# Score matmuls of a sequence with the head group as the innermost loop

### What does this kernel compute?

```python
def _L0_attn_ref(x, ...):                    # x: 16 sequences x 512 rows x 128 channels, 16 heads of 8
    nrm = jnp.sqrt(jnp.sum(x * x, axis=-1, keepdims=True)) * C ** (-0.5)
    x_ = x / jnp.maximum(nrm, 1e-8) * rms_w
    q, k, v, ff = jnp.split(jnp.einsum('btc,oc->bto', x_, w_qkvff), [C, 2 * C, 3 * C], axis=-1)
    q = xpos_apply(q, downscale=False)
    k = xpos_apply(k, downscale=True)
...
    scores = jnp.einsum('bhtd,bhsd->bhts', q, k) * hd ** (-0.5)
    scores = scores * decay_mask(H, T)[None]
    y = jnp.einsum('bhts,bhsd->bhtd', scores, v)
...
    return x + ff_out + y                    # group norm, gate, projection and feed-forward left out here

xn = _layernorm(x, axis=-1)
s = _L0_attn_ref(xn, ...)
g = _silu(_L0_ffn_ref(xn, ...))              # 16 experts, 4 chosen per row, and a shared one
x = x + s * g
```

### What was edited?

The loops over the chunk and the three parts are now outside, and the loop over the head groups is innermost, so that four successive matmuls read four different groups of 32 partitions and write four different banks. The number of matmuls and their operands are as before, and so is the order of the three parts within one result. The semaphore that tells that a group's scores are done is now incremented by the last matmul of the group in the last round, so that all four increments come with the last four matmuls of the sequence; before, they came after each quarter.

```diff
-                for h in range(GROUPS):
-                    for n in range(CHUNKS):
-                        rows, cols = slice(32 * h, 32 * h + 32), slice(CHUNK * n, CHUNK * n + CHUNK)
-                        for i, (a, c) in enumerate(PARTS):
+                for n in range(CHUNKS):
+                    cols = slice(CHUNK * n, CHUNK * n + CHUNK)
+                    for i, (a, c) in enumerate(PARTS):
+                        for h in range(GROUPS):
+                            rows = slice(32 * h, 32 * h + 32)
                             last = nc.tensor.matmul(banks[:, h, cols], k_heads[rows, a, n * P:(n + 1) * P],
                                                     q_16[rows, c, cols], start=i == 0, stop=i == 2)
-                    last.then_inc(s_sc, 1)
+                            if n == CHUNKS - 1 and i == 2:
+                                last.then_inc(s_sc, 1)
```

### What does the profiler show before the change?

How to read it: one execution, slowest core, us unless ns; L and a number is a source line. 1 busy time by engine, 2 the same in 40 slices (tenths; PEclk the granted TensorE clock), 3 DMA queues, 4 the chain that set the end, 5 groups by cost and what they waited for, 6 DMA issues and landing times. The chain is left out here.

```text
span 762.9 us, 28921 instructions
## 1 busy us (share of the span) xinstructions
PE 649.4 (85%) x11249; PEld 532.1 (70%) x11249; DVE 528.8 (69%) x1407; ACT 477.8 (63%) x974; POOL 363.7 (48%) x284
## 2 busy tenths in 40 slices
PE   0086889988898888878998759999999999999997
PEld 0065767776777677766777547777777777777775
DVE  2859768767888787878878755666666666666663
ACT  1165644764576546754576556777777777777774
POOL 2132323432243323432343206777777777777775
PEclk9996866767777767786668659999999999999999
DMA  8400000000000000000000010101010011110011
GB/s 258 137 22 9 18 16 0 14 14 14 0 14 14 14 0 14 14 14 14 0 14 15 4 44 1 28 28 27 27 27 27 27 27 27 27 27 27 27 29 41
DMA packets 22847, 21.06 MB, mean 28 GB/s; under 512 B 1328, under 2 KB 18000, under 8 KB 22688
## 3 DMA queue, kind: packets, MB, share of 16 engines
q1 hardware_dynamic: 22032, 18.76, 8.0%
q10 hardware_dynamic: 576, 1.51, 0.7%
q0 software_dynamic: 208, 0.36, 0.1%
HBM read 12.24 MB, written 4.19 MB: 22 GB/s over the span
## 5 line engine op out<-in xcount | busy, mean ns | idle before, releaser
L1024 POOL TENSOR_TENSOR hidden_lo<-hidden,hidden_hi 128x512 fp32r<-128x512 f32 x160 | 205.8, 1294 | 84.6 <-ACT hidden_hi L1159 82.0
L1270 DVE TENSOR_TENSOR hidden<-act_out,banks 128x512 f32<-128x512 f32 x128 | 87.6, 685 | 74.8 <-POOL hidden_lo L1024 62.8
L1053 PE MATMUL banks<-x_t,late_w_hi 128*128 128x512 f32 x352 | 114.0, 405 | 4.6 <-DVE x_t L1214 4.6
L1159 ACT CAST hidden_hi<-hidden 128x512 fp32r<-128x512 f32 x160 | 98.2, 614 | 12.5 <-DVE hidden L1270 12.2
L1151 ACT ACTIVATE act_out<-banks 128x512 f32<-128x512 f32 x128 | 75.7, 592 | 37.3 <-PE banks L1053 37.2
L899 POOL TENSOR_TENSOR scratch<-scratch 128x512 f32<-128x512 f32 x16 | 20.5, 1278 | 143.8 <-PE banks L538 142.4
L516 PE MATMUL banks<-q,k_heads 32*128 32x32 f16 x3072 | 81.1, 183 | 9.0 <-DVE scratch L764 7.8
L516 PEld LDWEIGHTS banks<-q,k_heads 32*128 32x128 f16 x3072 | 79.3, 99 | 10.0 <-issue 9.6
L655 ACT COPY vexp<-scratch 32x128 f32<-32x128 f32 x256 | 75.4, 295 | 2.8
L1053 PEld LDWEIGHTS banks<-x_t,late_w_hi 128*128 128x128 f32 x352 | 64.9, 192 | 16.9 <-DVE late_w_lo L1209 4.7
L907 POOL TENSOR_TENSOR ff_lo<-scratch,ff_hi 128x512 fp32r<-128x512 f32 x32 | 51.1, 1615 | 45.8 <-ACT ff_hi L622 45.8
(11 more groups left out here) (161 smaller groups left out, 1485.6 us busy)
## 6 DMA issues: line engine op xcount, KB each, us to landing
xn_all<-scratch SPq DMA_DIRECT2D x16, 256.0 KB, 2.3
c_rows<-x SPq DMA_DIRECT2D x16, 256.0 KB, 2.9
out<-c_rows SPq DMA_DIRECT2D x16, 256.0 KB, 2.4
rope<-t_rope ACTq DMA_DIRECT2D x1, 1024.0 KB, 12.8
late_raw<-w_up SPq DMA_DIRECT2D x1, 704.0 KB, 8.5
late_raw<-w_down SPq DMA_DIRECT2D x1, 640.0 KB, 5.6
router_raw<-t_router SPq DMA_DIRECT2D x1, 512.0 KB, 3.5
skip_all<-w_up ACTq DMA_DIRECT2D x1, 320.0 KB, 5.0
```

Source lines behind the costliest of these rows:

```text
L1024: nc.gpsimd.tensor_tensor(hidden_lo[k % 5], hidden[k % 2], hidden_hi[k % 5].bitcast(F32), ALU.subtract).then_inc(s_lo, 1)
L1053: last = nc.tensor.matmul(out, weights[a][:, block * P:(block + 1) * P], rhs[c], start=i == 0, stop=i == 2)
L1159: nc.scalar.copy(hidden_hi[k % 5], hidden[k % 2]).then_inc(s_hi, 1)
L1270: nc.vector.tensor_tensor(hidden[k % 2], act_out[m % 2], banks[:, B + m % 2, :], ALU.mult).then_inc(s_h, 1)
```

### How long did it take before?

| | before |
|---|---|
| time, median of 3 (lowest to highest) | 765.38 us (764.74 to 768.36) |
| span of the profiled execution (no other time of its own is recorded) | 762.9 us |
| TensorE busy, share of the span | 649.4 us, 85% |
| TensorE weight loads | 532.1 us, 70% |
| VectorE busy | 528.8 us, 69% |
| ScalarE busy | 477.8 us, 63% |
| GpSimd busy | 363.7 us, 48% |
| score matmuls (line L516), 3072 | 81.1 us |

### What was predicted before the run?

The prediction took the path from the scores to the transposition of k to be bound by VectorE, with TensorE waiting. Its sum was 765.4 + 5 - 1 + 0, up to +10: 769 us, range 755 to 782.

### Faster or slower?

Slower: a run takes 1.3% more time than it did.

| | before | after |
|---|---|---|
| median of 4 (lowest to highest) | 766.04 us (764.74 to 768.36) | 776.95 us (775.0 to 780.02) |
| ratio, 95% interval | | 1.0127 (1.0074 to 1.0181) |
| span of the profiled execution | 762.9 us | 773.2 us |
| TensorE busy | 649.4 us | 603.5 us |

What follows compares the result with a forecast made beforehand.

Steps and rivals of the forecast that it cites:

- The scores get faster by 2.5 to 3 us per sequence: Attention loop, TensorE: 192 score matmuls fall from 5.01 us to 1.9 to 2.5 us, at 10 to 13 ns each.
- Little of it lies on the path, since VectorE sets the transposition: Scores to transposition of k: the path runs through VectorE's masks and rotation, so TensorE's saving mostly becomes a longer wait.
- The path through the masks becomes 0.1 to 0.7 us longer per sequence: Scores to transposition: masking may start only when all groups are done; 1.5 to 10 us over 15 sequences, entered as +5.
- A longer idle time may leave the clock low, a few us: Transposition to next projection: TensorE may stay at the lower clock, 5.1 against 3.7 us; entered as 0, up to +10.
- 1 us of gain in the last sequence: Last sequence, where nothing else is woven in: faster scores save 1 us, entered as -1.
- The strongest way to the other side, that dense scores keep the clock high: Sequences end in 3.7 us, not 5.1; half gaining 1.4 us, masks no later: about 754 us; chance of faster 0.25.

### Why was the prediction right in direction, partly by luck?

The kernel became slower, 776.95 us against 766.04 us, where the forecast was a little slower, 769 us in a range of 755 to 782 us. The main cause is where TensorE's low clock falls. TensorE is done with the scores of a sequence 3.25 us earlier, but the transposition of k must wait for VectorE as before, so TensorE's idle time there rose from 27.1 to 76.7 us in all. Behind that idle time the granted clock is lower: from the transposition to the next scores, where TensorE is nearly always busy, its mean fell from 0.82 to 0.72, and that stretch rose from 10.6 to 11.4 us per sequence, 11.7 us in 14 sequences. With 14 matmuls put into the idle time of the changed kernel, whose results nothing reads, the mean clock there was 0.90 and the kernel took 758.19 us instead of 776.95 us.

The direction was right partly by luck. The forecast added 5 us for a longer path through the masks, took off 1 us, and put the clock at 0, up to 10 us. Apart from stops that nobody expected, the path through the masks cost nothing, and the clock, left out of the middle value, cost 11.7 us.

- **The scores get faster by 2.5 to 3 us per sequence.** Right, and a little more: 5.01 to 1.76 us. 26 ns per matmul became 9.2 ns, where 10 to 13 ns were taken from other small matmuls. The Trainium skill, "TensorE: Matmul & The Clock Gate", Part 3, says that matmuls on different groups of 32 partitions run concurrently, and gives a speed-up of 3.07 for four of 512 columns; the trace is near it, with 5.01 / 1.76 = 2.85 for 32 columns.
- **Little of it lies on the path, since VectorE sets the transposition.** Right. With the old order and only the joint release of the groups, the rotation of k and the transposition both came 3.0 us later, and the kernel took 820.27 us.
- **The path through the masks becomes 0.1 to 0.7 us longer per sequence.** Wrong in sign: in sequences 3 to 14 the way from the scores to the transposition became 0.2 us shorter (168.75 instead of 171.36 us in 12 sequences). At 9.2 ns per matmul the last group is done soon enough for the two masks to run without the gaps that they had.
- **A longer idle time may leave the clock low, a few us.** The right mechanism, and the term that was mis-sized: it measured 11.7 us. The forecast took about half of the sequences to be at the lower clock between the transposition and the projection. That was so before, with eight of fourteen at 4.6 to 5.4 us and six at 3.6 to 3.7 us; after the change all fourteen take 4.9 us or more. That alone is 11.0 us.
- **1 us of gain in the last sequence.** The profiled executions show 1.6 us from its scores to the experts' stage, but a kernel with the same last sequence, and the old order in two earlier ones, took 0.6 us more than before there. So this gain is not shown.
- **Not foreseen:** stops of 2.0 to 2.8 us in the middle of the scores of the first two sequences and of the last but one, on nothing that the profile shows. In the first two the way to the transposition became 4.7 us longer, because the masks wait for the last group. With the old order in the first sequence and in the last but one, the first lost its stop but for 0.23 us, yet the kernel took 776.48 us, so what the stops cost in the end was not settled.
- **The strongest way to the other side, that dense scores keep the clock high** so that every sequence ends in 3.7 us, did not occur: none does. In the sequence at 274.55 us the six matmuls right behind the scores still start 0.43 us apart, as before the change, the distance at 1.2 GHz; at 2.4 GHz it is 0.23 us.

The interleaved order itself is not what lowers the clock. With the old order and two thirds of the score matmuls left out, the idle time rose to 49.8 us, and the stretch behind the transposition took 11.3 us at a mean clock of 0.73. With the old order, all matmuls and the groups released together, it took 11.4 us at 0.72. The Trainium skill, "TensorE: Matmul & The Clock Gate", Part 1, says that the clock depends on how busy the engine has recently been; the trace agrees in the mean over the sequences. The length of the one wait just before does not settle it: in the kernel before, the clock from the transposition to the projection was 0.50 behind 2.07 us of idle time in one sequence and 1.00 behind 2.14 us in another.

### What carries over to other kernels?

Work taken from an engine that then has to wait for another one is worth nothing by itself, and on TensorE it can cost: look at what stands behind the wait, and at the granted clock there, before counting the gain. Where the wait can't be shortened, move real work into it; even work that nothing reads brought 18.8 us here. Releasing several groups together at the end, instead of one by one, is free only as long as the producer is fast: with the slow order it cost some 45 us here, and the two sequences in which TensorE stops in the middle of the scores lost 4.7 us on the way to the transposition.

### What did the runs show of the hardware that was not expected?

- Matmuls of 32 moving columns that go round four groups of partitions and four banks take 9.2 ns each (192 in 1.76 us, at a granted clock of 0.50 in the sequence at 274.55); one group after the other they take 26 ns each (192 in 5.06 us, also at 0.50, in the sequence at 291.45). The Trainium skill, "TensorE: Matmul & The Clock Gate", Part 1, says that the distance never drops below about 25 ns, however few the columns; that agrees with the old order, and the new one is below it.
- The 128 state updates take 1.29 us even right behind a projection at the lower clock (its matmuls start 0.43 us apart, the updates follow at 297.96 in the changed kernel): the granted clock over the updates themselves is 1.00 there. At 0.50, in the last sequence of that kernel (at 446.93), they took 1.67 us.
- The granted clock falls only some time into a wait: over the 4.97 us of idle time its mean is still 0.90, over all fourteen such waits 0.78. The low clock is paid in the work that follows.
